# Three narrow products into one set of columns in place of a cross half: the down product of a routed feed-forward

## The chip, the core and the metric

The kernel runs on one core of one Trainium2 chip. TensorE, VectorE (DVE in the rows), ScalarE (ACT), GpSimd (POOL) and SyncE (SP) run side by side and wait for each other by semaphores. The metric is the device time of one execution in microseconds; the figure of a kernel is the median of its runs.

## The reference

The input `x` is 16 images of 32 channels and 32 x 32 pixels. Two residual stages follow each other, both mixtures of experts.

```python
x = x + conv_moe(layernorm_over_channels(x))    # 4,096 tokens of d = 128 (2x2 patches of 32 channels)
t = to_tokens(x)
t = t + ffn_moe(layernorm(t))                   # 16 experts that choose their top 8 of 1,024 tokens
x = from_tokens(t)

# conv_moe: 8 experts, the top 2 of each token, gate = softmax weights of the two, scaled to sum 1
for e in range(8):
    val, g = split(xp @ w1[e])                  # 128 -> 2 x 256
    out += gate[:, e] * ((val * sigmoid(g)) @ w2[e])    # 256 -> 128
```

All of it is float32. The change lies in the last line, the product by `w2[e]`, called the down product.

## The kernel before

**Routing.** The first stage normalises the tokens, picks two experts for each, and GpSimd sends every token's row twice, by indirect transfers, into a buffer in memory (`slot_x`) sorted by expert. There are 85 tiles of 128 such slots, padded to 86, worked on as 43 pairs, p = 0 to 42. The tiles belong to three units of the images (31, 31 and 23 tiles), so that the results of one unit can be fetched back while the next is worked on.

**The pair loop.** Each engine runs its own list in the order of the code, one iteration per p. TensorE's iteration p is: transpose the rows of pair p+1 (`rows`, L1235), up product of pair p (`up`, L1242 to L1244), transpose the gated rows of pair p-1 (`mid`, L1252), down product of pair p-2 (`down`, L1263 and L1265). ScalarE's list is `part_x(p+1)` (L579), `stage_step(p)`, `sigmoid(p)` (L583), `part_h(p-1)` (L587), `copy_cross(p-2)` (L592). VectorE's list is `part_x(p+1)` (L910), some late table work and `stage_step(p)`, `gated(p)` (L915), `part_h(p-1)` (L920), `finish_rows(p-2)` (L930). An iteration of two more p's empties the pipeline: p = 43 and 44 have no new rows and no up product.

**Precision by parts.** A product of float32 matrices is made of three products in the faster type f32r: ScalarE casts an operand to its high part (`xs_hi`, `hs_hi`), VectorE subtracts to get the low part (`xs_lo`, `hs_lo`), and hi x hi, hi x lo and lo x hi are summed. The weights are split the same way before the loop; `w2_parts` holds for each block of 128 hidden rows the high 128 columns and then the low 128 columns beside each other. Every product is preceded by its own load of the stationary block (the rows call it PEld LDWEIGHTS).

**The down product before.** For each tile `a` of the pair and each half `k` of the 256 hidden rows, `hs_hi` multiplies 256 columns, high and low part of `w2` at once, into 256 columns of PSUM bank 7, and `hs_lo` multiplies the high 128 columns into the first 128 of them. So the left 128 columns hold hi x hi + lo x hi, and the right 128 hold hi x lo, the cross half. ScalarE copies the cross half out to `cross`; VectorE adds the left half to it and writes `rows_out`, after waiting for the store of the buffer's previous rows (`slot_stored`, six tiles back, `OBUF`). The next down product waits for `rows_out_ready`. SyncE stores `rows_out` to memory, 14 tiles behind its loads (`LAG`).

**Around the loop's end.** `stage_step` puts the second stage's preparation of halves 0 to 3 of the images into late iterations: scaling by the gates on ScalarE (`by_gate`), residual additions, sums, centring and variances on VectorE. At p = 43 and 44 ScalarE loads a table and scales the rows of half 4. After the loop VectorE goes on with `centre(3)` (L973), `add_first(4)` (L948), `add_second(4)` (L952), `variance2(3)` (L987), and ScalarE with `squares(3)` (L606). GpSimd fetches rows back (`gather_back`, L503), the last unit's after all of its stores have landed.

Of the kernel before, what the change touches and what calls it, by code (L numbers as in the profile page):

```python
# [9 lines left out]
P = 128  # L10
D = CHAN * Q
# [31 lines left out]
GBUF, OBUF, LAG = 8, 6, 14  # L43
# [5 lines left out]
def metaformer_moe_kernel(nc, x, router_w, w1, w2, gate_w, gate_b, weight1, weight2, out):  # L49
    fp32, f32r, bf16, i32 = mybir.dt.float32, mybir.dt.float32r, mybir.dt.bfloat16, mybir.dt.int32  # L50
    ALU, ACT, AX = mybir.AluOpType, mybir.ActivationFunctionType, mybir.AxisListType
# [13 lines left out]
    with ctx:  # L65
        def sb(name, shape, dt=fp32):
            return ctx.enter_context(nc.sbuf_tensor(name, shape, dt))

        def sem(name):
            return ctx.enter_context(nc.semaphore(name))  # L70
# [83 lines left out]
        rows_out = room3[:, GBUF * D:(GBUF + OBUF) * D].rearrange("p (u d) -> p u d", d=D)  # L154
# [3 lines left out]

        xs_hi, xs_lo = (sb(name, [P, 2, 2 * P], f32r) for name in ("xs_hi", "xs_lo"))
        hs_hi, hs_lo = (sb(name, [P, 2, 2, 2 * P], f32r) for name in ("hs_hi", "hs_lo"))  # L160
        cross = sb("cross", [P, 2, 2, D])

        x1 = xa[:, :, :].rearrange("p s (j q b c) -> p s j q b c", j=2, q=Q, c=CHAN)
# [13 lines left out]
        bank = ctx.enter_context(nc.psum_tensor("bank", [P, 8, 512], fp32))  # L178
# [24 lines left out]
        xs_psum, xs_hi_ready, xs_ready = sem("xs_psum"), sem("xs_hi_ready"), sem("xs_ready")  # L203
        up_psum, sig_ready, glu_ready = sem("up_psum"), sem("sig_ready"), sem("glu_ready")
        hs_psum, hs_hi_ready, hs_ready = sem("hs_psum"), sem("hs_hi_ready"), sem("hs_ready")
        down_psum, cross_ready, rows_out_ready = sem("down_psum"), sem("cross_ready"), sem("rows_out_ready")
        slot_stored = [sem(f"slot_stored{i}") for i in range(OBUF)]
        back_loaded = [[sem(f"back_loaded{n}_{i}") for i in range(2)] for n in range(HALVES)]
        back_scaled, centred, squared, var2_ready, std2_ready, xn_ready = (sem(n) for n in (
# [25 lines left out]
        def sort_views(n, ph):  # L235

            s, j = n // 2, n % 2
            return (sorted_half(n)[:, ph * 256:(ph + 1) * 256].rearrange("p (pw hp wp) -> p pw hp wp", pw=2, wp=GRID),
                    xa[:, s, j * HPIX:(j + 1) * HPIX].rearrange("p (hp ph wp pw) -> p ph pw hp wp", ph=2, pw=2,
                                                                wp=GRID)[:, ph])  # L240
# [21 lines left out]

        router_out, gate_out = bank[:, 7, 2 * P:2 * P + Q * EXP1], bank[:, 7, 3 * P:3 * P + EXP2]

        down_bank = bank[:, 7, :].rearrange("p (a n) -> p a n", a=2)

        def up_banks(p):

# [45 lines left out]
        def spread(ap, n):  # L314

            return ap.unsqueeze(2).to_broadcast([ap.shape[0], ap.shape[1], n])
# [200 lines left out]
        def _(act):  # L517
# [13 lines left out]
            for n in range(2):  # L531
                act.wait_ge(x_first_loaded[n], 16)
                for ph in range(PATCH):
                    last = nc.scalar.copy(*sort_views(n, ph))
# [42 lines left out]
            def part_x(p):  # L577
                act.wait_ge(xs_psum, p + 1)
                nc.scalar.copy(xs_hi[:, p % 2, :], bank[:, 0, 0:2 * P]).then_inc(xs_hi_ready, 1)  # L579

            def sigmoid(p):
                act.wait_ge(up_psum, p + 1)
                nc.scalar.activation(sig[:, p % 2], up_banks(p)[:, :, HID:UP], ACT.Sigmoid).then_inc(sig_ready, 1)  # L583

            def part_h(p):
                act.wait_ge(hs_psum, p + 1)
                nc.scalar.copy(hs_hi[:, p % 2].rearrange("p a n -> p (a n)"), bank[:, 5 + p % 2, :]  # L587
                               ).then_inc(hs_hi_ready, 1)

            def copy_cross(p):  # L590
                act.wait_ge(down_psum, p + 1)
                nc.scalar.copy(cross[:, p % 2], down_bank[:, :, D:2 * D]).then_inc(cross_ready, 1)  # L592

            def by_gate(n, i):

# [18 lines left out]
            def stage_step(p):  # L614
                for n in range(EARLY_HALVES):
                    if p in (STAGE_START[n], STAGE_START[n] + 1):
                        by_gate(n, p - STAGE_START[n])
                    if p == STAGE_START[n] + 6:
                        squares(n)
                if p == PAIRS:  # L620
                    load_table(ACT.Sqrt, 5)
                    by_gate(4, 0)
                if p == PAIRS + 1:
                    by_gate(4, 1)

            n = PAIRS
            part_x(0)
            for p in range(n + 2):
                if p + 1 < n:
                    part_x(p + 1)  # L630
                stage_step(p)
                if p < n:
                    sigmoid(p)
                if 1 <= p <= n:
                    part_h(p - 1)
                if p >= 2:
                    copy_cross(p - 2)

            def copy_rows(n):  # L640
# [90 lines left out]
        def _(dve):  # L731
# [97 lines left out]
            def tile_table(u):  # L829

                a, b = UNIT_START[u], UNIT_START[u + 1] if u + 1 < UNITS else TABLE
                span = slice(a, b)
                dve.wait_ge(dve_step, steps[0])
                link(nc.vector.tensor_tensor_scan(end_of[:, u], one_chain[:, :], tiles_of[:, u], 0.0, ALU.mult, ALU.add))
                link(nc.vector.tensor_scalar(gap_of[:, u], tiles_of[0:1, u], -float(P), float(REGION), ALU.mult, ALU.add))
                cmp, gap = tile_cmp[:, 0:b - a], tile_gap[:, 0:b - a]
                wide = [1, b - a, EXP1]
                link(nc.vector.tensor_tensor(cmp, place_row[:, span].unsqueeze(2).to_broadcast(wide),
                                             end_of[0:1, u].unsqueeze(1).to_broadcast(wide), ALU.is_ge))
                link(nc.vector.tensor_tensor(gap, cmp, gap_of[:, u].unsqueeze(1).to_broadcast(wide), ALU.mult))  # L840
                link(nc.vector.reduce_sum(tile_exp[:, span], cmp, AX.X))
                link(nc.vector.tensor_scalar(tile_off[:, span], tile_exp[:, span], float(EXP1 - 1), float(UP), ALU.min,
                                             ALU.mult))
                link(nc.vector.reduce_sum(tile_gaps[:, span], gap, AX.X))
                nc.vector.tensor_tensor(tile_row[:, span], tile_gaps[:, span], row_start[:, span], ALU.add
                                        ).then_inc(table_ready, 1)
# [61 lines left out]
            def part_x(p):  # L908
                dve.wait_ge(xs_hi_ready, p + 1)
                nc.vector.tensor_tensor(xs_lo[:, p % 2, :], bank[:, 0, 0:2 * P], xs_hi[:, p % 2, :].bitcast(fp32),  # L910
                                        ALU.subtract).then_inc(xs_ready, 1)
# [9 lines left out]
                                        hs_hi[:, p % 2].rearrange("p a n -> p (a n)").bitcast(fp32),  # L921
                                        ALU.subtract).then_inc(hs_ready, 1)

            def finish_rows(p):
                dve.wait_ge(cross_ready, p + 1)
                for t in (2 * p, 2 * p + 1):
                    if t >= OBUF:
                        dve.wait_ge(slot_stored[t % OBUF], 16 * (t // OBUF))
                b = 2 * p % OBUF
                nc.vector.tensor_tensor(rows_out[:, b:b + 2, :], down_bank[:, :, 0:D], cross[:, p % 2], ALU.add  # L930
                                        ).then_inc(rows_out_ready, 1)

            def token_rows(n):

                return x1[:, n // 2, n % 2]
# [71 lines left out]
            for v in range(2):  # L1007
                last = nc.vector.tensor_tensor(
                    gate_bd[:, v, v * 64:(v + 1) * 64].rearrange("p (b e) -> p b e", e=EXP2),
                    gate_out.unsqueeze(1).to_broadcast([P, SET_IMG, EXP2]),  # L1010
                    spread(own4[:, :], EXP2), ALU.mult)
            last.then_inc(gate_bd_ready, 1)
            n = PAIRS
            part_x(0)
            for p in range(n + 2):
                if p + 1 < n:
                    part_x(p + 1)
                if p in (1, 2):
                    tile_table(p)
                if p in (4, 5, 6):  # L1020
                    back_rows(p - 4)
                if p == 7:
                    make_gates()
                stage_step(p)
                if p < n:
                    gated(p)
                if 1 <= p <= n:
                    part_h(p - 1)
                if p >= 2:
                    finish_rows(p - 2)  # L1030

            def score_max(g):
# [86 lines left out]
        def _(pe):  # L1120
            mm = nc.tensor.matmul
# [57 lines left out]
            def count_unit(u):  # L1179
# [33 lines left out]
               start=True, stop=True).then_inc(gate_t_ready, 1)  # L1213
# [13 lines left out]
            w2_flat = w2_parts[:, :, :, :].rearrange("p t a d -> p (t a d)")  # L1227
# [28 lines left out]
            def down(p, offs):  # L1256
                pe.wait_ge(hs_ready, p + 1)
                if p:
                    pe.wait_ge(rows_out_ready, p)
                for a in range(2):  # L1260
                    for k in range(2):
                        h_hi, h_lo = (h[:, p % 2, a, k * P:(k + 1) * P] for h in (hs_hi, hs_lo))
                        mm(down_bank[:, a], h_hi, w2_flat[:, bass.ds(offs[a] + k * 2 * D, 2 * D)],  # L1263
                           start=(k == 0), stop=False)
                        last = mm(down_bank[:, a, 0:D], h_lo, w2_flat[:, bass.ds(offs[a] + k * 2 * D, D)],  # L1265
                                  start=False, stop=(k == 1))
                last.then_inc(down_psum, 1)

            n, offs = PAIRS, {}
# [209 lines left out]
```

## Time and profile before

| | |
|---|---|
| median of 3 runs | 258.51 us (257.89 to 258.8) |
| profiled execution | 258.67 us, its span 257.0 us |
| TensorE busy | 206.4 us (80% of the span) |
| VectorE busy | 181.7 us (71%) |
| ScalarE busy | 144.3 us (56%) |
| GpSimd busy | 136.5 us (53%) |

The profile is of one execution; the span is the time between its first and last instruction, and the execution's own time is a little longer. Busy shares are means over the three parts of the kernel, so each part has to be looked at by itself. A matmul's row starts when it comes up in order (its weight load may still be running), and its end is modelled; steps from start to start are safer than durations.

### The profile page before, as it was taken

How to read it: one execution, taken by the hardware profiler on the slowest of the kernel's cores; microseconds unless marked ns; L12 is line 12 of the kernel's file. 1: busy time of each engine (PE TensorE's matmuls, PEld its weight loads, DVE VectorE, ACT ScalarE, POOL GpSimd, SP SyncE). 2: the span in 40 equal slices, each digit the busy share in tenths (PEclk: the TensorE clock that was granted, in tenths of full speed). 3: DMA queues.
4: the chain of work that ended last, by engine and by line, in shares of the span. 5: the costliest groups of instructions: out<-in, count | busy, mean ns of one | idle time of the engine just before them, and what ended most of it. 6: DMA issues, size and time to landing. Idle time of an engine off the chain costs nothing. (4 is left out here: it accounts for less than half of the span.)

```text
span 257.0 us, 4953 instructions
## 1 busy us (share of the span) xinstructions
PE 206.4 (80%) x1459; PEld 174.8 (68%) x1459; DVE 181.7 (71%) x426; ACT 144.3 (56%) x326; POOL 136.5 (53%) x179
## 2 busy tenths in 40 slices
PE   2958353758899999999999999999942935899892
PEld 2947242746688999888998889988732425576780
DVE  1599988956999666666667899897739579565422
ACT  4543419414455565655677779758756357456512
POOL 7916777787777777017777400577774774000000
PEclk9995955578999999999999999999975685899999
DMA  6998974444154544335555433454331221000404
GB/s 214 263 210 217 261 209 140 123 118 137 62 155 138 149 137 137 112 90 134 143 139 150 129 91 88 118 140 109 92 92 51 55 52 41 0 4 0 163 3 163
DMA packets 42006, 31.05 MB, mean 121 GB/s; under 512 B 8044, under 2 KB 36732, under 8 KB 41980
## 3 DMA queue, kind: packets, MB, share of 16 engines
q1 hardware_dynamic: 37752, 22.32, 31.5%
q0 software_dynamic: 4096, 8.40, 11.6%
q8 instruction: 13, 0.21, 0.3%
q14 instruction: 13, 0.11, 0.2%
q10 hardware_dynamic: 132, 0.02, 0.0%
HBM read 15.63 MB, written 15.07 MB: 120 GB/s over the span
## 5 line engine op out<-in xcount | busy, mean ns | idle before, releaser
L503 POOL DMA_INDIRECT room<-slot_rows,back_i x64 | 62.2, 972 | 51.1 <-DMA slot_rows<-room 32.5
L489 POOL DMA_INDIRECT slot_x<-xn,slot_i x64 | 63.2, 987 | 25.7 <-issue 18.9
L915 DVE TENSOR_TENSOR room<-bank,room 128x512 f32<-128x512 f32 x43 | 29.6, 689 | 27.7 <-ACT room L583 27.7
L1263 PE MATMUL bank<-w_parts,hs_hi 128*128 x172 | 46.0, 344 | 3.4 <-DVE room L930 3.4
L583 ACT ACTIVATE room<-bank 128x512 f32<-128x512 f32 x43 | 25.6, 595 | 33.9 <-PE bank L1244 33.0
L1265 PE MATMUL bank<-w_parts,hs_lo 128*128 x172 | 38.7, 225 | 0.0
L1242 PE MATMUL bank<-w_hi,xs_hi 128*128 x86 | 38.4, 446 | 0.0
L1263 PEld LDWEIGHTS bank<-w_parts,hs_hi 128*128 128x128 f32 x172 | 33.0, 192 | 4.2 <-issue 4.2
L1243 PE MATMUL bank<-w_lo,xs_hi 128*128 x86 | 34.5, 401 | 0.0
L1244 PE MATMUL bank<-w_hi,xs_lo 128*128 x86 | 34.3, 398 | 0.0
L1265 PEld LDWEIGHTS bank<-w_parts,hs_lo 128*128 128x128 f32 x172 | 33.5, 195 | 0.0
L920 DVE TENSOR_TENSOR hs_lo<-bank,hs_hi 128x512 fp32r<-128x512 f32 x43 | 29.2, 679 | 2.0 <-ACT hs_hi L587 2.0
L1252 PE MATMUL bank<-ident,room 128*128 128x128 f32 x172 | 25.9, 273 | 1.5 <-DVE room L915 1.5
L1252 PEld LDWEIGHTS bank<-ident,room 128*128 128x128 f32 x172 | 21.1, 139 | 7.9 <-DVE room L915 2.5
L587 ACT CAST hs_hi<-bank 128x512 fp32r<-128x512 f32 x43 | 25.1, 583 | 1.4 <-PE bank L1252 1.4
L592 ACT COPY cross<-bank 128x256 f32<-128x256 f32 x43 | 16.0, 372 | 11.8 <-PE bank L1265 11.4
L579 ACT CAST xs_hi<-bank 128x256 fp32r<-128x256 f32 x43 | 16.3, 380 | 8.9 <-PE bank L1235 8.9
L1235 PE MATMUL bank<-ident,room 128*128 128x128 f32 x86 | 17.8, 289 | 2.9 <-DMA room<-slot_x 2.0
L910 DVE TENSOR_TENSOR xs_lo<-bank,xs_hi 128x256 fp32r<-128x256 f32 x43 | 17.7, 412 | 2.8 <-ACT xs_hi L579 2.8
L930 DVE TENSOR_TENSOR room<-bank,cross 128x256 f32<-128x256 f32 x43 | 17.8, 413 | 2.3 <-issue 2.1
L1244 PEld LDWEIGHTS bank<-w_hi,xs_lo 128*128 128x128 f32 x86 | 16.4, 191 | 4.1
L1242 PEld LDWEIGHTS bank<-w_hi,xs_hi 128*128 128x128 f32 x86 | 16.6, 194 | 2.1
(181 smaller groups left out, 362.6 us busy)
## 6 DMA issues: line engine op xcount, KB each, us to landing
room<-slot_x SPq DMA_DIRECT2D x86, 64.0 KB, 2.0
slot_rows<-room SPq DMA_DIRECT2D x86, 64.0 KB
room<-in_L_conv_w_dram SPq DMA_DIRECT2D x4, 512.0 KB, 12.2
out_dram<-room SPq DMA_DIRECT2D x8, 256.0 KB, 2.2
xa<-in_x_dram SPq DMA_DIRECT2D x3, 512.0 KB, 5.8
slot_x<-zeros SPq DMA_DIRECT2D x3, 512.0 KB
slot_x<-zeros SPq DMA_DIRECT2D x24, 64.0 KB
slot_x<-xn,slot_i POOLq DMA_INDIRECT x64
```

Of the source, the lines that this page charges most:

```text
L489: nc.gpsimd.indirect_dma_start(slot_x[:, :], bass.IndirectOffsetOnAxis(ap=slot_i[:, k, t:t + 1], axis=0), xn[:, t, :], None).then_inc(x_se ...
L503: nc.gpsimd.indirect_dma_start(back[:, t, k, :], None, slot_rows[UNIT_OF_HALF[n]][:, :], bass.IndirectOffsetOnAxis(ap=back_i[:, k, t:t + 1 ...
L583: nc.scalar.activation(sig[:, p % 2], up_banks(p)[:, :, HID:UP], ACT.Sigmoid).then_inc(sig_ready, 1)
L587: nc.scalar.copy(hs_hi[:, p % 2].rearrange("p a n -> p (a n)"), bank[:, 5 + p % 2, :]).then_inc(hs_hi_ready, 1)
L915: nc.vector.tensor_tensor(glu[:, p % 2], up_banks(p)[:, :, 0:HID], sig[:, p % 2], ALU.mult).then_inc(glu_ready, 1)
L920: nc.vector.tensor_tensor(hs_lo[:, p % 2].rearrange("p a n -> p (a n)"), bank[:, 5 + p % 2, :], hs_hi[:, p % 2].rearrange("p a n -> p (a n ...
L1242: mm(o, x_hi, w1_hi[:, bass.ds(offs[a], UP)], start=True, stop=False)
L1243: mm(o, x_hi, w1_lo[:, bass.ds(offs[a], UP)], start=False, stop=False)
L1244: last = mm(o, x_lo, w1_hi[:, bass.ds(offs[a], UP)], start=False, stop=True)
L1252: last = nc.tensor.transpose(bank[:, 5 + p % 2, i * P:(i + 1) * P], glu[:, p % 2, a, k * P:(k + 1) * P], ident[:, :])
L1263: mm(down_bank[:, a], h_hi, w2_flat[:, bass.ds(offs[a] + k * 2 * D, 2 * D)], start=(k == 0), stop=False)
L1265: last = mm(down_bank[:, a, 0:D], h_lo, w2_flat[:, bass.ds(offs[a] + k * 2 * D, D)], start=False, stop=(k == 1))
```

## The change

The cross half is given up. All three products of a tile and a half `k` go into the same 128 columns of bank 7, each 128 columns wide, so that the bank holds finished rows: the `hs_hi` product of 256 columns becomes two of 128. ScalarE copies the finished rows straight to `rows_out` and takes over the wait for the buffer; VectorE's addition goes, and the buffer `cross` with it. In the bank only the very first product of a pair now clears what was there (`start=(a == k == 0)`).

```diff
-        cross = sb("cross", [P, 2, 2, D])
...
-        down_bank = bank[:, 7, :].rearrange("p (a n) -> p a n", a=2)
+        down_bank = bank[:, 7, 0:2 * D].rearrange("p (a n) -> p a n", a=2)
...
-            def copy_cross(p):
+            def copy_down(p):
                 act.wait_ge(down_psum, p + 1)
-                nc.scalar.copy(cross[:, p % 2], down_bank[:, :, D:2 * D]).then_inc(cross_ready, 1)
+                for t in (2 * p, 2 * p + 1):
+                    if t >= OBUF:
+                        act.wait_ge(slot_stored[t % OBUF], 16 * (t // OBUF))
+                b = 2 * p % OBUF
+                nc.scalar.copy(rows_out[:, b:b + 2, :], down_bank[:, :, :]).then_inc(rows_out_ready, 1)
...
                 if p >= 2:
-                    copy_cross(p - 2)
+                    copy_down(p - 2)
...
-            def finish_rows(p):
-                dve.wait_ge(cross_ready, p + 1)
-                for t in (2 * p, 2 * p + 1):
-                    if t >= OBUF:
-                        dve.wait_ge(slot_stored[t % OBUF], 16 * (t // OBUF))
-                b = 2 * p % OBUF
-                nc.vector.tensor_tensor(rows_out[:, b:b + 2, :], down_bank[:, :, 0:D], cross[:, p % 2], ALU.add
-                                        ).then_inc(rows_out_ready, 1)
...
-                if p >= 2:
-                    finish_rows(p - 2)
...
-                        mm(down_bank[:, a], h_hi, w2_flat[:, bass.ds(offs[a] + k * 2 * D, 2 * D)],
-                           start=(k == 0), stop=False)
-                        last = mm(down_bank[:, a, 0:D], h_lo, w2_flat[:, bass.ds(offs[a] + k * 2 * D, D)],
-                                  start=False, stop=(k == 1))
+                        mm(down_bank[:, a], h_hi, w2_flat[:, bass.ds(offs[a] + k * 2 * D, D)],
+                           start=(a == k == 0), stop=False)
+                        mm(down_bank[:, a], h_hi, w2_flat[:, bass.ds(offs[a] + k * 2 * D + D, D)],
+                           start=False, stop=False)
+                        last = mm(down_bank[:, a], h_lo, w2_flat[:, bass.ds(offs[a] + k * 2 * D, D)],
+                                  start=False, stop=(a == k == 1))
                 last.then_inc(down_psum, 1)
```

## Rows read from the trace of the kernel before

**Rows 1.** The page's slices: granted TensorE clock, 40 equal slices, tenths of full.

```profile
PEclk9995955578999999999999999999975685899999
```

**Rows 2.** Busy time by stretch: us busy (instructions) per engine, granted clock, DMA.

```profile
72.00:184.00 112.00, 112.00 (x764) 99.91 (x763) 86.39 (x183) 75.71 (x188) 63.13 (x67) 1.00 0.45 125
```

**Rows 3.** Timeline of TensorE, three places in the loop: start, us, instruction.

```profile
72.07 0.37 PE L1263 MATMUL bank<-w_parts,hs_hi 128*128 x1
...
122.34 0.33 PE L1263 MATMUL bank<-w_parts,hs_hi 128*128 x1
122.51 0.22 PE L1265 MATMUL bank<-w_parts,hs_lo 128*128 x1
122.57 0.33 PE L1263 MATMUL bank<-w_parts,hs_hi 128*128 x1
...
180.88 0.36 PE L1263 MATMUL bank<-w_parts,hs_hi 128*128 x1
```

**Rows 4.** Timeline of the weight loads in one down product.

```profile
122.05 0.19 PEld L1263 LDWEIGHTS bank<-w_parts,hs_hi 128*128 128x128 f32 x1
122.16 0.19 PEld L1265 LDWEIGHTS bank<-w_parts,hs_lo 128*128 128x128 f32 x1
122.28 0.19 PEld L1263 LDWEIGHTS bank<-w_parts,hs_hi 128*128 128x128 f32 x1
...
122.98 0.20 PEld L1235 LDWEIGHTS bank<-ident,room 128*128 128x128 f32 x2
```

**Rows 5.** Groups by line: count, busy us, mean ns, idle before and releaser.

```profile
L1265 PE MATMUL bank<-w_parts,hs_lo 128*128 x172 | 38.7, 225 | 0.0
...
L930 DVE TENSOR_TENSOR room<-bank,cross 128x256 f32<-128x256 f32 x43 | 17.8, 413 | 2.3 <-issue 2.1 <-ACT cross L592 0.3
L1243 PEld LDWEIGHTS bank<-w_lo,xs_hi 128*128 128x128 f32 x86 | 16.6, 194 | 1.9
```

**Rows 6.** Timeline of TensorE at the loop's start and end: in brackets idle before.

```profile
69.12 0.36 PE L1263 MATMUL bank<-w_parts,hs_hi 128*128 x1 [0.45 <-DVE room L930]
...
189.65 0.55 PE L1263 MATMUL bank<-w_parts,hs_hi 128*128 x1 [2.53 <-DVE room L930]
...
190.11 0.52 PE L1263 MATMUL bank<-w_parts,hs_hi 128*128 x1
...
190.54 0.52 PE L1263 MATMUL bank<-w_parts,hs_hi 128*128 x1
```

**Rows 7.** Line 1263 from 63 to 66: durations in ns, first and last start.

```profile
L1263 PE MATMUL bank<-w_parts,hs_hi x4: 330/332/357, 64.9 to 65.6; 128*128 x4
...
L1263 PEldq FUSED_REGOPS  x2: 51/51/51, 64.9 to 65.1; - x2
```

**Rows 8.** Timeline of VectorE at the loop's start, at its end and later.

```profile
67.89 0.67 DVE L920 TENSOR_TENSOR hs_lo<-bank,hs_hi 128x512 fp32r<-128x512 f32 x1
...
188.40 0.69 DVE L920 TENSOR_TENSOR hs_lo<-bank,hs_hi 128x512 fp32r<-128x512 f32 x1 [2.01 <-ACT hs_hi L587]
189.00 0.41 DVE L930 TENSOR_TENSOR room<-bank,cross 128x256 f32<-128x256 f32 x1
...
192.09 0.42 DVE L930 TENSOR_TENSOR room<-bank,cross 128x256 f32<-128x256 f32 x1 [2.08 <-issue]
...
194.47 0.69 DVE L987 TENSOR_REDUCE gvar<-square 128x16 f32<-128x512 f32 x1
...
223.71 1.13 DVE L961 SCALAR_TENSOR_TENSOR xa<-room,gates,xt 128x128 f32<-128x128 f32 x4
```

**Rows 9.** Timeline of GpSimd: first and last gather of the last unit.

```profile
195.34 0.94 POOL L503 DMA_INDIRECT room<-slot_rows,back_i  x1 [3.14 <-DMA slot_rows<-room]
...
214.95 0.97 POOL L503 DMA_INDIRECT room<-slot_rows,back_i  x1 [0.30 <-issue]
```

**Rows 10.** Timeline of ScalarE at the loop's end.

```profile
191.63 0.37 ACT L592 COPY cross<-bank 128x256 f32<-128x256 f32 x1 [1.89 <-PE bank L1265]
193.15 0.63 ACT L606 ACTIVATE square<-xn 128x512 f32<-128x512 f32 x1 [1.15 <-DVE xn L973]
```

More of the change, by code:

```diff
@@ L205, in metaformer_moe_kernel @@
         hs_psum, hs_hi_ready, hs_ready = sem("hs_psum"), sem("hs_hi_ready"), sem("hs_ready")
-        down_psum, cross_ready, rows_out_ready = sem("down_psum"), sem("cross_ready"), sem("rows_out_ready")
+        down_psum, rows_out_ready = sem("down_psum"), sem("rows_out_ready")
         slot_stored = [sem(f"slot_stored{i}") for i in range(OBUF)]
```

## The prediction

> **What bounds the kernel now.** I read the page's slices first, then the busy time by stretches, then the groups by line, then single instructions of TensorE and its weight loads around one pair of tiles, and last the two ends of the pair loop. All times are us unless marked.
>
> The kernel has three parts: routing up to about 55, the loop over 43 pairs of slot tiles up to about 191.5, and the second feed-forward to 257.0. The change touches the loop alone. In the slices the reader is to see that TensorE's clock is at its upper level of 2.4 GHz from slice 11 to slice 29 [rows 1]. The stretches then say who bounds the loop: from 72 to 184 TensorE is busy in 112 of 112 us while VectorE is busy in 86.4 and ScalarE in 75.7 [rows 2]. Nobody makes TensorE wait there, so whatever is taken from VectorE in that stretch is worth nothing there, and whatever is given to TensorE is paid in full.
>
> The period confirms it: the down product of the third pair begins at 72.07 and that of the fortieth at 180.88, so 37 periods take 108.81 and one takes 2.941 [rows 3].
>
> **What limits TensorE inside the down product.** A pair's down product is now four times (a 256-column product by h_hi, a 128-column product by h_lo). The first of one such two comes up at 122.34, its h_lo product at 122.51, the next h_hi product at 122.57: 0.23 for the two [rows 3]. Their columns alone, 384 at 2.4 GHz, are 0.16. The weight loads explain the rest: they start at 122.05, 122.16, 122.28 and so on, and the ninth (that of the next stage) starts at 122.98, so eight steps take 0.93 and one takes 0.116 [rows 4]. The steps are equal although every other product has twice the columns; so the loads run back to back, each product streams while the next load runs, and a product of 256 columns or fewer costs one load, 0.116. Products of the same stationary block don't share a load: the up product's second line has 86 loads of its own for its 86 products, with the block of the line ahead of it [rows 5].
>
> **The change part by part.**
>
> *TensorE.* Columns per pair stay the same (4 x 384 = 12 x 128). Products and loads go from 8 to 12. The operation added is in the trace already: a 128-column product of the same types into the same bank, the h_lo product, 172 of them [rows 5]. What is not there is three such in a row. From below, if the second use of h_hi cost no load, four more products cost 0. From above, the longer of the two steps between products, 0.17, would make it 4 x 0.17 = 0.68 per pair. I take the load's step, which doesn't depend on which product precedes: 4 x 0.116 = 0.465 per pair, a period of 3.41. At full clock that is 43 x 0.465 = 20.0.
>
> Rule and row stand apart in one place here. The Trainium skill, "TensorE: Matmul & The Clock Gate", section "Back-to-back issue gap", gives a sustained stream of loads and 128-column products about 81 ns per product. By that figure twelve would take an estimated 0.97 and the change would cost almost nothing; this trace has 116 ns.
>
> *The clock of the last down product.* It starts at 189.65 after 2.53 of idling, and its twos come at 0.46 and later 0.43 apart, not 0.23 [rows 6]: the lower level, 1.2 GHz, and a load's step there is about 0.215. I take the same level after the change, so the four added loads of this one product cost 0.86.
>
> The same page's section "LDWEIGHTS (loading the stationary operand)" has a load take columns / 1.2, which is 107 ns for 128, and 4 x 0.107 per pair would make 18.4 of the 20.0. [...]
>
> *ScalarE.* The copy of 128x256 out of PSUM stays, with another target. It gets the wait for the store six tiles back. Behind it in order stand the next pairs' sigmoid and casts, for which TensorE waits. The last rows were finished at 192.09 + 0.42 = 192.51, and POOL's gather, which waits for their store to land, starts at 195.34, 2.8 later [rows 8, 9]; three periods of 3.41 lie between two uses of a buffer, 10.2 in all. Cost 0.
>
> *VectorE.* 43 additions of 0.413, 17.8 in all, go [rows 5]. None of it is worth anything between 72 and 184 [rows 2]. At the ends it is:
>
> Loop start. The first down product begins at 64.9 [rows 7], the second at 69.12, after 0.45 of waiting for the first pair's addition [rows 6]: 4.2 for a period of 2.94, so TensorE stands 1.3 in all there, and the 0.465 that the first product grows by goes into that. The second is then released by hs_lo instead of the addition, done at 67.89 + 0.67 = 68.56 [rows 8]; at the loop's end TensorE started 0.24 after its releaser (189.00 + 0.41 to 189.65), so here it starts at 68.8, 0.32 earlier than before although the product ahead is 0.465 longer. Net gain 0.78.
>
> Loop end. Pair 42 is the last one, counted from 0. Its hs_lo starts at 188.40, after 2.01 of waiting for ScalarE [rows 8], which first copies the result of down(40), loads a table and scales four tiles. So hs_lo(42) is late by the 41 down products 0 to 40: 41 x 0.465 - 0.78 = 18.3. The longer down(41) lies under that wait of 2.53 [rows 6] and costs nothing. Down(42) waits no more for the addition at 189.00 but for hs_lo itself, done at 189.09: 0.32 earlier. So its start is late by 17.95, its end by 17.95 + 0.86 = 18.8, and with it ScalarE's copy, now from 191.63 to 210.4 [rows 10].
>
> After the loop. Before, VectorE summed half 3, stood 2.08 until that copy, added, centred half 3, did two residual additions for half 4, and took the variance of half 3 at 194.47 [rows 8]. Without the addition of the loop it goes straight on from hs_lo, at about 207.3 in the new count, and has the sum, the centring and the two residual additions, some 0.65 each in their place, done at about 209.9. The variance needs ScalarE's square of half 3, which stands behind the copy on ScalarE: before 193.15 to 193.78, now copy at 210.4, square from 210.7 to 211.3 [rows 10]. So the variance starts at about 211.4 where it started at 194.47: late by 16.9. From there the chain over VectorE, ScalarE and TensorE is as before. POOL's last gathers start late by 18.3 (18.8 less the 0.46 of the addition) [rows 9], 1.4 more than the rest. The last of them ended at 215.9, and what it fetched was used at 223.71 [rows 8, 9], 7.8 later, of which 1.4 may go; cost 0.
>
> **Sum.** 20.0 + 0.4 (last product at the lower clock) - 0.465 (down(41) hidden) - 0.78 - 0.32 - 1.9 (VectorE's tail freed, 18.8 to 16.9) = 16.9. The profiled execution took 258.67 with a span of 257.0; 258.67 + 16.9 = 275.6, and from the median, 258.51, 275.4. Forecast 275.5, 6.5% slower.
>
> **Rivals.**
>
> *The second use of h_hi is free (other side).* If the reload were skipped or hidden, TensorE would keep 2.941 per pair, and the ends alone would move: down(1) 0.32 earlier, the last copy 0.65 earlier (those 0.32 and the 0.32 of the addition that down(42) no longer waits for), the square behind it from 191.3 to 191.9, the variance at 192.0 instead of 194.47. That gives 258.67 - 2.4 = 256.3. It decides wherever an added product costs under 0.0145 (2.4 of 19.3 times 0.116). Against it: equal load steps behind 256 and behind 128 columns [rows 4], and 86 loads for a block already there [rows 5]. For it: no row has this sequence in this bank. 4 in 100.
>
> *Loads run faster in a row of narrow products.* If twelve took no longer than eight do now, 0.93, their step would be 0.078 and the time the same 256.3. Against it: of the eight loads in a row at 0.116, four stood behind a 128-column product and were no faster [rows 4]. 2 in 100. The figure of 81 ns in the Trainium skill's section named above speaks for this rival; by it the estimate is 257.7.
>
> *TensorE's clock falls in the loop.* A pair moves 5,376 columns (six transposes of 128, six up products of 512, 1,536 in the down product), 2.24 at 2.4 GHz; that share of the period falls from 2.24 of 2.94 to 2.24 of 3.41. A pair at the lower clock would cost about another 3.4; two of them make 282. Against it: the clock stays up through all 38 periods [rows 1, 2]. 4 in 100.
>
> *The sequencer becomes the limit.* 0.2 more per pair, 43 x 0.2 = 8.6, so 284. Against it: the sequencer is ahead [rows 7]. 3 in 100.
>
> **Chances.** The forecast has the remaining 87 in 100. Its own range is 272.5 to 278.5: low, if the last down product runs at the upper clock (12 x 0.116 instead of 12 x 0.215, 1.2 less) and the clock rises sooner in what follows, which has TensorE at the lower level in the chain; high, if VectorE's gains at the ends (3.0) don't come. For the range I go a little into the cases above and below: 271.5 to 280. About 0.3% is what a measurement of this kernel can tell from no change. Faster by more than that 0.05, within it 0.02, slower 0.93.
>
> **What will show it.** Right: 12 loads per down product 0.116 apart; a period of 3.41 in the loop with TensorE still never idle; VectorE's share in the loop down by the addition; the last TensorE idle stretch before down(42) ended by hs_lo; the variance of half 3 right behind ScalarE's square. Wrong: a load step other than 0.116, fewer loads than products, a granted clock below 1 inside the loop, TensorE waiting for ScalarE's copy, or a stall of the gathers after the loop.

## The result and the profile after

| | before | after |
|---|---|---|
| median | 258.65 us (4 runs, 257.89 to 260.7) | 275.44 us (4 runs, 274.48 to 275.95) |
| ratio, 95% interval | | 1.0632 [1.0564, 1.0699] |
| profiled execution, its span | 258.67, 257.0 | 275.95, 274.2 |

The kernel became 6.3% slower; the forecast was 275.5 and 6.5%. The medians lie 16.8 apart, the two profiled executions 17.3. As before, all times below are us unless marked, and down(p) is the down product of pair p.

First the stretch inside the loop, busy time by engine, in the kernel after:

```profile
72.00:184.00 112.00, 112.00 (x796) 101.28 (x795) 67.67 (x130) 64.59 (x160) 55.02 (x58) 1.00 0.40 112
```

Against [rows 2]: TensorE is busy in 112 of 112 us still, at the upper clock. VectorE has fallen from 86.4 to 67.7, and nothing came of it. The same 112 us hold 796 matmuls instead of 764 although a pair now has 24 instead of 20: fewer pairs went by.

The period, from the third down product to the fortieth, and one down product in between (timeline of TensorE after):

```profile
73.53 0.31 PE L1255 MATMUL bank<-w_parts,hs_hi 128*128 x1
...
120.75 0.30 PE L1255 MATMUL bank<-w_parts,hs_hi 128*128 x1
120.90 0.28 PE L1257 MATMUL bank<-w_parts,hs_hi 128*128 x1
121.01 0.27 PE L1259 MATMUL bank<-w_parts,hs_lo 128*128 x1
121.12 0.28 PE L1255 MATMUL bank<-w_parts,hs_hi 128*128 x1
...
198.34 0.31 PE L1255 MATMUL bank<-w_parts,hs_hi 128*128 x1
```

37 periods take 124.81, so one takes 3.373 against 2.941 in [rows 3]: 0.432 more. The loads of the same down product, from its second to its twelfth:

```profile
120.84 0.19 PEld L1257 LDWEIGHTS bank<-w_parts,hs_hi 128*128 128x128 f32 x1
120.95 0.19 PEld L1259 LDWEIGHTS bank<-w_parts,hs_lo 128*128 128x128 f32 x1
121.06 0.19 PEld L1255 LDWEIGHTS bank<-w_parts,hs_hi 128*128 128x128 f32 x1
...
121.95 0.19 PEld L1259 LDWEIGHTS bank<-w_parts,hs_lo 128*128 128x128 f32 x1
```

Ten steps take 1.11, so one takes 0.111. The 0.116 that the forecast read from [rows 4] is not quite its counterpart. The eighth and last load of that down product, in the timeline of the loads before:

```profile
122.85 0.19 PEld L1265 LDWEIGHTS bank<-w_parts,hs_lo 128*128 128x128 f32 x1
```

From 122.05 to here are seven steps of 0.114. The eighth, 0.13, leads to the load of the next stage and comes once per pair in either kernel (0.14 in the kernel after). In the kernel after, every product has a load of its own, the second by h_hi (L1257) too.

The end of the loop: TensorE, then VectorE, ScalarE and GpSimd, in timelines of the kernel after; they answer to [rows 6], [rows 8], [rows 10] and [rows 9].

```profile
203.69 0.30 PE L1255 MATMUL bank<-w_parts,hs_hi 128*128 x1 [0.18 <-ACT room L595]
...
207.53 0.45 PE L1255 MATMUL bank<-w_parts,hs_hi 128*128 x1 [2.28 <-DVE hs_lo L923]
207.77 0.42 PE L1257 MATMUL bank<-w_parts,hs_hi 128*128 x1
207.99 0.41 PE L1259 MATMUL bank<-w_parts,hs_lo 128*128 x1
208.21 0.41 PE L1255 MATMUL bank<-w_parts,hs_hi 128*128 x1
```

```profile
206.71 0.69 DVE L923 TENSOR_TENSOR hs_lo<-bank,hs_hi 128x512 fp32r<-128x512 f32 x1 [2.76 <-ACT hs_hi L586]
...
209.36 0.69 DVE L946 TENSOR_TENSOR xa<-xa,room 128x512 f32<-128x512 f32 x1
211.37 0.69 DVE L981 TENSOR_REDUCE gvar<-square 128x16 f32<-128x512 f32 x1 [1.32 <-ACT square L609]
```

```profile
210.36 0.37 ACT L595 COPY room<-bank 128x256 f32<-128x256 f32 x1 [2.31 <-PE bank L1259]
210.63 0.63 ACT L609 ACTIVATE square<-xn 128x512 f32<-128x512 f32 x1
```

```profile
213.56 0.94 POOL L502 DMA_INDIRECT room<-slot_rows,back_i  x1 [10.55 <-DMA slot_rows<-room]
```

How much later each place comes than before, which shows where the 17.2 between the two spans arose:

| place | before | after | later by | forecast |
|---|---|---|---|---|
| down(0) | 64.88 | 65.18 | 0.30 | 0 |
| down(2) | 72.07 | 73.53 | 1.46 | 0.15 |
| down(39) | 180.88 | 198.34 | 17.46 | 17.35 |
| down(42) | 189.65 | 207.53 | 17.88 | 17.95 |
| ScalarE's last copy | 191.63 | 210.36 | 18.73 | 18.8 |
| variance of half 3 | 194.47 | 211.37 | 16.90 | 16.9 |
| end of the span | 257.0 | 274.2 | 17.2 | 16.9 |

### The profile page after: what moved, and what is told of

Read it like the earlier page. It is cut to its first block, busy times and chain, and to the rows that moved or that the text cites. A ratio compares the mean times of both kernels' runs of the same rounds, so it can differ in the third digit from the quotient of the medians.

```text
span 274.2 us, 5426 instructions
## 1 busy us (share of the span) xinstructions
PE 226.8 (83%) x1631; PEld 195.5 (71%) x1631; DVE 171.7 (63%) x383; ACT 144.0 (53%) x326; POOL 135.9 (50%) x179
## 4 chain that ended last, share of the span: by engine, by line
PE 67%; DVE 17%; ACT 5%; issue 4%; DMA 3%; POOL 3%; DVEq 0%; SPq 0%; ACTq 0%
PE bank L1234 7%; PE bank L1235 7%; PE bank L1236 7%; PE bank L1259 7%; PE bank L1257 7%; PE bank L1244 7%; PE bank L1255 6%; PE bank L1227 4%; POOL slot_x L488 3%; PE bank L1350 2%; PE bank L1313 2%; DVE gvar L758 2%; PE bank L1304 1%; DMA rw<-in_L_conv_router_w_dram 1%; PE bank L1330 1%
## 5 line engine op out<-in xcount | busy, mean ns | idle before, releaser
L502 POOL DMA_INDIRECT room<-slot_rows,back_i x64 | 61.4, 960 | 69.4 <-DMA slot_rows<-room 50.7
L1255 PE MATMUL bank<-w_parts,hs_hi 128*128 x172 | 49.2, 286 | 2.5 <-DVE hs_lo L923 2.3
L1257 PE MATMUL bank<-w_parts,hs_hi 128*128 x172 | 47.9, 278 | 0.0
L1259 PE MATMUL bank<-w_parts,hs_lo 128*128 x172 | 47.8, 278 | 0.0
L1255 PEld LDWEIGHTS bank<-w_parts,hs_hi 128*128 128x128 f32 x172 | 33.6, 195 | 3.0 <-issue 3.0
L1236 PE MATMUL bank<-w_hi,xs_lo 128*128 x86 | 34.9, 405 | 0.0
L1257 PEld LDWEIGHTS bank<-w_parts,hs_hi 128*128 128x128 f32 x172 | 33.6, 195 | 0.0
L595 ACT COPY room<-bank 128x256 f32<-128x256 f32 x43 | 16.0, 372 | 29.0 <-PE bank L1259 28.4
L913 DVE TENSOR_TENSOR xs_lo<-bank,xs_hi 128x256 fp32r<-128x256 f32 x43 | 18.2, 423 | 20.5 <-ACT xs_hi L578 20.0
```

The costliest lines, as they stand in the source:

```text
L502: nc.gpsimd.indirect_dma_start(back[:, t, k, :], None, slot_rows[UNIT_OF_HALF[n]][:, :], bass.IndirectOffsetOnAxis(ap=back_i[:, k, t:t + 1 ...
L1236: last = mm(o, x_lo, w1_hi[:, bass.ds(offs[a], UP)], start=False, stop=True)
L1259: last = mm(down_bank[:, a], h_lo, w2_flat[:, bass.ds(offs[a] + k * 2 * D, D)], start=False, stop=(a == k == 1))
```

## The experiments

The theory under test: a narrow product (256 columns or fewer) costs the step of its load, whatever its columns and whatever block was loaded ahead; VectorE's addition is worth nothing inside the loop and some 2.5 us at the loop's ends (0.32 at the start, 0.32 ahead of the last down product, 1.9 behind it). Each run was timed beside the kernel before, on the same chip.

**The split alone (e1_split_only).** The kernel before with

```diff
-                        mm(down_bank[:, a], h_hi, w2_flat[:, bass.ds(offs[a] + k * 2 * D, 2 * D)],
+                        mm(down_bank[:, a, 0:D], h_hi, w2_flat[:, bass.ds(offs[a] + k * 2 * D, D)],
                            start=(k == 0), stop=False)
+                        mm(down_bank[:, a, D:2 * D], h_hi, w2_flat[:, bass.ds(offs[a] + k * 2 * D + D, D)],
+                           start=False, stop=False)
```

> Of the change only the split: the product of 256 columns becomes two of 128, into the left and the right 128 columns as before; the copied cross half and VectorE's addition stay. Load theory: twelve loads per down product, 0.111 apart as in the changed kernel, period 3.37; the gains at the loop's ends that came from VectorE are missing (0.32 at the start, 0.32 ahead of the last down product, 1.9 behind it), so 275.4 + 2.5 = 278 (277 to 279). Rival, the price is that of accumulating into the same 128 columns: here the second product goes elsewhere, so its share would be gone, a period near 3.2 and a time near 270.

Measured: 277.05 (276.49 to 278.53), ratio 1.0682 [1.0628, 1.0736]. The third and the fortieth down product in its timeline of TensorE:

```profile
74.28 0.30 PE L1263 MATMUL bank<-w_parts,hs_hi 128*128 x1
...
199.09 0.30 PE L1263 MATMUL bank<-w_parts,hs_hi 128*128 x1
```

The period is 3.373, to the last digit that of the kernel after, though here the cross products go to columns of their own and VectorE still adds. So the whole price inside the loop is the split's, accumulating into the same columns costs nothing, and VectorE's addition is worth nothing there. The rival's 270 is out. Of the 2.5 expected between this kernel and the one after, the medians show 1.6, and the two intervals overlap: the size of the gain at the ends isn't settled by these times. Its place is seen in the timelines of ScalarE and VectorE here: VectorE stands again ahead of the last addition, which follows ScalarE's copy, and three more instructions come between the addition and the variance:

```profile
211.07 0.37 ACT L592 COPY cross<-bank 128x256 f32<-128x256 f32 x1 [2.27 <-PE bank L1267]
...
211.53 0.42 DVE L930 TENSOR_TENSOR room<-bank,cross 128x256 f32<-128x256 f32 x1 [2.46 <-issue]
...
213.92 0.69 DVE L987 TENSOR_REDUCE gvar<-square 128x16 f32<-128x512 f32 x1
```

From the start of the copy to that of the variance are 2.85 here, 2.84 in the kernel before (191.63 to 194.47) and 1.01 in the kernel after (210.36 to 211.37). The full change thus gains 1.83 behind the copy, of the 1.9 forecast.

**Eight narrow loads (e2_two_terms).** The kernel after with

```diff
-                        mm(down_bank[:, a], h_hi, w2_flat[:, bass.ds(offs[a] + k * 2 * D + D, D)],
-                           start=False, stop=False)
```

> The changed kernel without the second product of h_hi: the term hi x lo is left out of the sum, so per down product there are 8 loads with 128 columns each, a third of the columns fewer than before. Load theory: 8 loads take what they took before, period 2.90 to 2.94, and what is left are the gains at the ends, 256.3 (254.5 to 256.6). Rival, columns cost: 512 columns fewer per pair are 0.21, period 2.73, a time near 247.

Measured: 256.26 (255.59 to 256.95), ratio 0.9879 [0.9827, 0.993]. Third and fortieth down product:

```profile
72.93 0.31 PE L1255 MATMUL bank<-w_parts,hs_hi 128*128 x1
...
181.21 0.31 PE L1255 MATMUL bank<-w_parts,hs_hi 128*128 x1
```

The period is 108.28 / 37 = 2.926. A third of the down product's columns is gone, and the period is 0.014 shorter than before. So up to the 256 of a product before, columns are nearly free, and the number of products with their loads is everything; the rival's 2.73 and 247 are out. Beyond 256 this doesn't hold: the up product's products of 512 columns start at 121.02, 121.26 and 121.49 in the timeline of the kernel before, 0.235 apart. What is left over, 2.2 to 2.7 below the kernel before, is the gain at the ends; the forecast's rival "the second use of h_hi is free" had put it at 256.3.

**The second use of h_hi apart (e3_hi_apart).** The kernel after with the last two products in turned order:

```diff
-                        mm(down_bank[:, a], h_hi, w2_flat[:, bass.ds(offs[a] + k * 2 * D + D, D)],
+                        mm(down_bank[:, a], h_lo, w2_flat[:, bass.ds(offs[a] + k * 2 * D, D)],
                            start=False, stop=False)
-                        last = mm(down_bank[:, a], h_lo, w2_flat[:, bass.ds(offs[a] + k * 2 * D, D)],
+                        last = mm(down_bank[:, a], h_hi, w2_flat[:, bass.ds(offs[a] + k * 2 * D + D, D)],
```

> The changed kernel with the order of the three products turned: h_hi, h_lo, h_hi instead of h_hi, h_hi, h_lo; nothing is left out. Load theory: every product pays its load whatever block came ahead, so 275.4 as the changed kernel (within 0.5%), period 3.37. Rival, the second use of a block that is already loaded is cheaper: then this order loses that, a period above 3.37 and up to 3.41, 277 or more.

Measured: 275.3 (272.99 to 275.94), ratio 1.063 [1.0575, 1.0685]. First, second and third down product:

```profile
65.10 0.30 PE L1255 MATMUL bank<-w_parts,hs_hi 128*128 x1
...
68.92 0.30 PE L1255 MATMUL bank<-w_parts,hs_hi 128*128 x1
...
72.29 0.31 PE L1255 MATMUL bank<-w_parts,hs_hi 128*128 x1
```

The fortieth begins at 197.09, so the period is 124.80 / 37 = 3.373 again. A block that is already loaded is loaded anew at full price, in either order.

**A fourth product (e5_four_terms).** The kernel after with one more product per tile and half:

```diff
+                        last = mm(down_bank[:, a], h_lo, w2_flat[:, bass.ds(offs[a] + k * 2 * D + D, D)],
+                                  start=False, stop=(a == k == 1))
```

> The changed kernel with a fourth narrow product, h_lo by the low part of the weights (a term that the reference's product has and the other kernels leave out): 16 loads per down product. Load theory: four more steps of 0.111, period 3.81 to 3.82, 275.4 + 43 x 0.444 = 294.5 (293 to 295.5). Rival, the sequencer: with four more address calculations per pair it falls behind, steps above 0.111 and a time above 297.

Measured: 293.9 (293.0 to 294.64), ratio 1.1339 [1.1279, 1.1399].

```profile
73.27 0.31 PE L1255 MATMUL bank<-w_parts,hs_hi 128*128 x1
...
214.60 0.31 PE L1255 MATMUL bank<-w_parts,hs_hi 128*128 x1
```

The period is 141.33 / 37 = 3.820. With 8, 12 and 16 narrow products it is 2.926, 3.373 and 3.820: 0.447 for four, both times, 0.1116 for one. It is a straight line, so up to sixteen no sequencer falls behind and no clock gives way in these 37 periods.

One rival no run separates: every product has exactly one load, so a fixed price of 0.1116 for the product itself would give the same line. For counting products it makes no difference. The trace of the kernel before speaks for the load. Line 1356, in the second feed-forward, from 241.5 to 244.2:

```profile
L1356 PEld LDWEIGHTS bank<-xn,room x32: 132/137/137, 241.5 to 243.7; 128*64 128x64 f32 x32
L1356 PE MATMUL bank<-xn,room x32: 272/273/323, 241.5 to 243.8; 128*64 128x128 f32 x32
```

With a stationary block of 64 columns instead of 128, and 128 moving columns as in the narrow products, the starts are about 0.07 apart at a granted clock of 1.00. The operands are others and the results go to another place, so this is a hint and not a proof.

**VectorE's order alone (e6_order_only).** The kernel before, with 256-column products, cross half and addition, and three instructions of VectorE's list moved ahead of the last pair's addition:

```diff
+                if p == n + 1:
+                    dve.wait_ge(small_loaded, 16 * SMALL_LOADS)
+                    centre(3)
+                    add_first(4)
+                    add_second(4)
                 if p >= 2:
                     finish_rows(p - 2)
...
-            dve.wait_ge(small_loaded, 16 * SMALL_LOADS)
-            centre(3)
-            add_first(4)
-            add_second(4)
             variance2(3)
```

> The kernel before with one move and nothing left out: in VectorE's list the centring of half 3 and the two residual additions of half 4 stand ahead of the last pair's addition instead of behind it, so that they fill the 2.08 in which VectorE stands there. Theory: of the change's gain behind the loop, 1.9, VectorE's standing is the whole, and no narrow product is needed for it: the variance of half 3 starts at about 192.6 instead of 194.47, the time is 1.9 shorter, 256.8 against 258.7 (256.3 to 257.3). Rival: the gain comes from the released wait of the last down product or from the clock behind the loop; then the move brings less than 0.5.

Measured: 256.9 (255.79 to 258.11) beside 259.14 of the kernel before, ratio 0.9897 [0.986, 0.9934]. VectorE's timeline:

```profile
190.91 0.68 DVE L968 TENSOR_REDUCE gsum<-xa 128x16 f32<-128x512 f32 x1
191.62 0.69 DVE L973 SCALAR_TENSOR_TENSOR xn<-gsum,xa 128x512 f32<-128x512 f32 x1
192.23 0.68 DVE L948 TENSOR_TENSOR xa<-xt,room 128x512 f32<-128x512 f32 x1
192.95 0.69 DVE L952 TENSOR_TENSOR xa<-xa,room 128x512 f32<-128x512 f32 x1
193.67 0.42 DVE L930 TENSOR_TENSOR room<-bank,cross 128x256 f32<-128x256 f32 x1
194.01 0.68 DVE L987 TENSOR_REDUCE gvar<-square 128x16 f32<-128x512 f32 x1
```

VectorE no longer stands ahead of the last addition, and the variance comes 2.78 behind the start of down(42) (191.23 here) instead of 4.82. Of these 2.04, 0.57 are not the order's: in this execution the last down product ran partly at the upper clock, and ScalarE's copy came 1.41 behind its start instead of 1.98. The other 1.47 are, of the 1.83 that the full change gains there; the last addition itself, 0.34 from its start to that of the variance, still stands in the way. The rival's 0.5 is out. So the gain behind the loop belongs to VectorE's standing and needs no narrow product. Nothing is left out of this kernel's sum. It is 1.0% faster than the kernel before, a small gain but with its whole interval below 1, and faster than the one after.

## Why the prediction was right, and where it was off

- **TensorE bounds the loop; relief of VectorE is worth nothing there.** Shown: 112 of 112 us busy in every kernel that ran, and the same period with and without the addition (e1_split_only).
- **Four more products cost four load steps.** The mechanism is shown by the line through 8, 12 and 16. The size was off: forecast 0.465 per pair, measured 0.432. The mis-sized term is the load's step. Part of that is the reading: 0.116 is a mean that takes in the step to the next stage, and inside the down product before it was 0.114. The added step is 0.1116, and the eight steps there were became shorter too, by 0.014 per pair, when the 256-column product went (e2_two_terms). Over 37 periods that is 16.0 instead of 17.2. The Trainium skill, "TensorE: Matmul & The Clock Gate", section "LDWEIGHTS (loading the stationary operand)", has a load take columns / 1.2, which is 107 ns for 128. The runs at the upper clock are 5 ns from that; at the lower one the products of down(42) start 0.214 apart (207.77 to 209.91 in ten steps). The 81 ns per product that the Trainium skill gives in the same page's section "Back-to-back issue gap", for a stream of loads and 128-column products, show in none of these runs: the narrow products step by 111.6 ns.
- **The new address.** Forecast: cost 0. Line 1257 has 172 address calculations in the kernel after, four per pair, of 46 to 51 ns each, and the loads start 0.111 apart all the same.
- **The loop's start.** Forecast: a gain of 0.78 that leaves down(2) late by 0.15. This step missed in the profiled execution, where down(2) was late by 1.16 beyond the 0.30 that it brought along. Not a wait but the clock took it, which the forecast had staying up: between the first two down products TensorE ran at the lower level (0.52 on the mean from 66.7 to 70.2). The same stretch in the kernel after and in e3_hi_apart (one row each; granted clock third from the end):

```profile
66.70:70.20 3.50, 3.50 (x14) 2.81 (x12) 2.38 (x7) 1.23 (x3) 2.71 (x3) 0.52 0.33 95
```

```profile
66.70:70.20 3.50, 3.48 (x24) 2.68 (x22) 3.40 (x9) 1.80 (x4) 2.65 (x3) 1.00 0.33 97
```

  In e3_hi_apart, at full clock, the second down product comes 3.82 behind the first (forecast 3.9) and the third 7.19, against 4.90 and 8.35 in the kernel after; with the addition still there, in e1_split_only, the second comes 4.29 behind. So the waits went as forecast and the rival "the clock falls in the loop" came true for part of one pair, at a price of some 1.2 instead of that rival's 3.4, in that execution. About 1.0 of it is the up product's: its matmuls start 0.43 apart there and 0.235 in e3_hi_apart. The execution of e3_hi_apart that was spared it took 272.99, the lowest of that kernel's four; of the 2.9 by which its span is shorter, 1.2 arose here, 0.5 in the last down product, which began at the upper clock, and 1.1 behind the variance. What decides it from run to run stays open.
- **The loop's end.** The down(41) that grew lies under the wait; hs_lo releases down(42); the last product runs at the lower clock (0.50 from 207.4 to 210.4); the variance stands right behind ScalarE's square: each is in the rows above, and the four places of the table from down(39) to the variance fall within 0.11 of the forecast. That exactness is partly luck: the smaller step (1.2 less) and the fallen clock (1.2 more) cancel.
- **ScalarE's copy with its new wait, cost 0.** It kept TensorE once, 0.18 ahead of down(41), under cover of the later wait. No store held it up: 41 of its 43 copies stood waiting for TensorE, and none for a store.
- **GpSimd's last gathers.** Late by 18.2, forecast 18.3. The last one ends at 233.8, and VectorE takes up its rows at 241.0 without a wait, 7.2 later (before 7.8): they held up nothing. The tail behind the variance grew from 62.5 to 62.8.
- **The signs of being wrong that the forecast named.** Three of them showed, each small: a load step other than 0.116, a granted clock below 1 for one stretch of the loop, and one wait for ScalarE's copy. The mechanism held, one term was too large, and the clock at the loop's start was not foreseen.

## What to carry to other kernels

Where weight loads run back to back, as here up to 256 columns, a matmul costs its load's step and not its columns: look at the steps from load to load, within one stage, and count products, before splitting a wide one. An addition taken off an engine that isn't the bound pays only where that engine stands on the path, here at the two ends of the loop, and most of the part behind the loop (1.5 of 1.8) could be had by moving three instructions. When one clock phase can move the total by half a per cent, compare periods inside the loop and not totals.

## What the runs showed of the hardware

Two things were not expected. The step between loads isn't one constant: 0.114 where 256-column and 128-column products alternate, 0.1116 where all are of 128, both at the upper clock. And TensorE's clock fell between the first two down products (0.52 on the mean) while TensorE was busy throughout, in one of the seven profiled executions; in the other six that stretch has 1.00. TensorE had waited 0.94 ahead of down(0), but the kernel before has a wait of 0.93 there, more idling in that stretch (busy 2.65 of 3.50), and the clock stayed up.
